# Tile 1's key and value blocks requested ahead of pair 0's gathers, its values turned in SBUF, and the stores and loads of tiles 2 and 3 moved in the queues

### What is the reference?

```python
q = rope(rms(x @ Wq)); k = rope(rms(x @ Wk)); v = x @ Wv
blk = take(block_tables, pos // 16)
k_blocks = k_blocks.at[blk, :, pos % 16, :].set(k)      # new rows go into the cache
v_blocks = v_blocks.at[blk, :, pos % 16, :].set(v)
k_all, v_all = k_blocks[block_tables], v_blocks[block_tables]   # stored as [block, group, offset, dim]
p = softmax(where(allowed_window, q @ k_all.T * 256**-0.5, -inf))
x = x + (p @ v_all) @ Wo
x = x + x_by_channel @ w1[cond]
x = x + x_by_channel @ w2[subj] + side[subj]
gate, up = x @ Wg + x @ Ag @ Bg, x @ Wu + x @ Au @ Bu   # adapter chosen by subj
h = silu(gate) * up
x = x + h @ Wd + h @ Ad @ Bd
```

### What does the change do?

1. Behind the turn of tile 0's values GpSimd now issues the loads of tile 1's values and keys, before pair 0's gathers; they stood behind those gathers.
2. SyncE stores tile 1's keys directly behind the new rows, ahead of the mixer rows and the first weights. Tile 1's values are turned on GpSimd into a second buffer `v_laid1`, and stored by one DMA behind the mixer blocks; that leaves four DMAs with runs of 128 bytes out. The buffer lies over the raw projection weights, so the turn waits for `q_psum`, and ScalarE's split of `b0` waits for the store.
3. Tile 2's loads are issued around that turn, behind pair 0's gathers, and no longer between the two halves of pair 1's gathers; its store comes, as before, behind the gate and up weights, which no longer have tile 1's store ahead of them. Tile 3's loads move to where pair 1's gathers end.

```diff
--- before.py
+++ after.py
@@ -131,7 +131,7 @@
 
 START_ORDER = (
     [("kt", 0), ("qscale", 0), ("scores", 0), ("mask", 1), ("kt", 1), ("den", 0), ("high", "a"), ("high", "g0"),
-     ("scores", 1), ("first", 0), ("pt0", 0), ("prod", 0), ("pt1", 0), ("den", 1), ("gather", 0), ("load", 2), ("gather", 1),
+     ("scores", 1), ("first", 0), ("pt0", 0), ("prod", 0), ("pt1", 0), ("den", 1), ("gather", 0), ("gather", 1), ("load", 3),
      ("low", "a"), ("low", "g0"), ("pv", 0), ("pt0", 1), ("wo", 0), ("high", "b0"), ("pt1", 1), ("mix", 0), ("pv", 1),
      ("xt", 0), ("xf", 0), ("low", "b0"), ("wo", 1), ("high", "u0"), ("low", "u0"), ("mix", 1), ("xt", 1), ("xf", 1),
      ("high", "b1")])
@@ -141,7 +141,7 @@
      ("kt", 0), ("prod", 1), ("scores", 0), ("mask", 1), "gate1", "up1", ("den", 0), "gate2", "up2", ("split", "g1"), "gate3",
      ("split", "u1"), "up3", ("use", "g1"), "gate4", ("pt0", 0), ("use", "u1"), "up4", ("pt1", 0), ("split", "d0"), "gate5",
      ("pv", 0), "up5", ("wo", 0), ("split", "d1"), ("mix", 0), ("kt", 1), "gate6", "up6", ("scores", 1), ("mask", 2), "gate7",
-     ("den", 1), ("gather", 0), ("load", 3), ("split", "ad"), "up7",
+     ("den", 1), ("gather", 0), ("split", "ad"), "up7",
      ("use", "d0"), ("use", "d1"), "down00", ("xt", 0), ("xf", 0), "down01", ("split", "bd"), ("pt0", 1), "down10", ("pt1", 1),
      "down11", ("use", "ad"), "down_lora0", ("pv", 1), ("gather", 1), "down_lora1", ("wo", 1), "tail0", ("mix", 1), "tail1",
      ("xt", 1), ("use", "bd"), "tail2", ("xf", 1)])
@@ -206,7 +206,7 @@
 
 
 
-        (v_laid,), (gu_raw,), (gu_low,) = share([("v_laid", [BK, BLOCK, KH], F32)], [("gu_raw", [P, 2 * KD, FF], F32)], [("gu_low", [P, 2 * KD, FF], F32R)])
+        (v_laid0,), (gu_raw,), (gu_low,) = share([("v_laid0", [BK, BLOCK, KH], F32)], [("gu_raw", [P, 2 * KD, FF], F32)], [("gu_low", [P, 2 * KD, FF], F32R)])
         (b_raw,), (b_low,) = share([("b_raw", [NR, 2 * FF], F32)], [("b_low", [NR, 2 * FF], F32R)])
         (sq0, sq1), (ad_raw,), (ad_low,) = share(
             [("sq0", [P, KHALF * KH], F32), ("sq1", [P, KHALF * KH], F32)],
@@ -219,9 +219,9 @@
         gu_high = sb("gu_high", [P, 2 * KD, FF], F32R)
         (mix_raw,), (first_t,), (d_high,) = share(
             [("mix_raw", [B, 2, T * T], F32)], [("first_t", [P, NG, P], F32)], [("d_high", [P, NF * D], F32R)])
-        (wq_raw, wk_raw, wv_raw, w_vkq), (b_high,) = share(
+        (wq_raw, wk_raw, wv_raw, w_vkq), (v_laid1,), (b_high,) = share(
             [("wq_raw", [P, 2, D], F32), ("wk_raw", [P, D], F32), ("wv_raw", [P, D], F32),
-             ("w_vkq", [P, KD, 512], F32)],
+             ("w_vkq", [P, KD, 512], F32)], [("v_laid1", [BK, BLOCK, KH], F32)],
             [("b_high", [NR, 2 * FF], F32R)])
         (wo_raw,), (ad_high,) = share([("wo_raw", [P, 2, GS, G * HD], F32)], [("ad_high", [P, NF * NR], F32R)])
         a_high = sb("a_high", [P, 2 * KD * NR], F32R)
@@ -289,6 +289,7 @@
         wblk_f = sb("wblk_f", [NW, 1])
         k_raw = early[:, 0:BELEMS]
         v_raw = early[:, BELEMS:2 * BELEMS]
+        v_laid = (v_laid0, v_laid1)
         wr_off = sb("wr_off", [NW, 1])
         wr_d = sb("wr_d", [NW, BLOCK])
         wr_e = sb("wr_e", [NW, BLOCK])
@@ -564,21 +565,27 @@
                 sp.dma_start(gu_raw[:, a * KD:(a + 1) * KD, c], src.rearrange("(k p) f -> p k f", p=P)[:, :, c]
                              ).then_inc(w_in[name], 16)
 
-            def first_rows():
-
-                lo = int(TILE_AT[0])
-                sp.wait_ge(k_in, 16)
+            def store_keys(t):
+
+                lo = int(TILE_AT[t])
+                sp.wait_ge(k_in, 16 * (t + 1))
                 for g in range(G):
                     sp.dma_start(table_rows[lo:lo + TILE_ROWS, g * HD:(g + 1) * HD].rearrange("(p o) d -> p o d", o=BLOCK),
                                  k_raw[:, g * BLOCK * HD:(g + 1) * BLOCK * HD].rearrange("p (o d) -> p o d", d=HD)
-                                 ).then_inc(k_out[0], 16)
-                sp.wait_ge(v_turned, 1)
-                sp.dma_start(table_rows[lo:lo + TILE_ROWS, KH:KV].rearrange("(p o) c -> p o c", o=BLOCK), v_laid[:, :, :]
-                             ).then_inc(v_out[0], 16)
-
-            first_rows()
+                                 ).then_inc(k_out[t], 16)
+
+            def store_values(t):
+
+                lo = int(TILE_AT[t])
+                sp.wait_ge(v_turned, t + 1)
+                sp.dma_start(table_rows[lo:lo + TILE_ROWS, KH:KV].rearrange("(p o) c -> p o c", o=BLOCK), v_laid[t][:, :, :]
+                             ).then_inc(v_out[t], 16)
+
+            store_keys(0)
+            store_values(0)
             new_rows(0)
             new_rows(1)
+            store_keys(1)
             sp.wait_ge(mix_eye, 1)
             for n in range(2):
                 sp.dma_start(mix_rows[n, :, :], mix_raw[:, n, :]).then_inc(mix_out, 16)
@@ -591,11 +598,14 @@
             gate_up("g0", Wg, 0, lower)
             sp.wait_ge(zero_set, 2)
             mix_blocks()
-            for a, src in enumerate((Bg, Bu)):
+            store_values(1)
+
+            def adapter_rows(a, src):
                 sp.dma_start(b_raw[:, a * FF:(a + 1) * FF], src.rearrange("n r f -> (n r) f")).then_inc(w_in[f"b{a}"], 16)
-                if a == 0:
-                    gate_up("u0", Wu, 1, lower)
-                    scatter_rows(1)
+
+            adapter_rows(0, Bg)
+            gate_up("u0", Wu, 1, lower)
+            adapter_rows(1, Bu)
             gate_up("g1", Wg, 0, upper)
             gate_up("u1", Wu, 1, upper)
             scatter_rows(2)
@@ -632,17 +642,33 @@
             pool.memset(first_bd[:, :, :], 0.0).then_inc(zero_set, 1)
             pool.memset(second_bd[:, :, :], 0.0).then_inc(zero_set, 1)
 
-            def load_blocks(t):
-                for dst, src, seen, done in ((k_raw, kb, k_out, k_in), (v_raw, vb, v_out, v_in)):
-                    if t == 1 and done is v_in:
-                        pool.wait_ge(v_turned, 1)
-                    elif t:
-                        pool.wait_ge(seen[t - 1], 16 * G)
-                    pool.indirect_dma_start(dst, None, src.rearrange("n g o d -> n (g o d)"),
-                                            bass.IndirectOffsetOnAxis(ap=blk_i[0:BK, t:t + 1], axis=0)).then_inc(done, 16)
+            def load_keys(t):
+
+                if t:
+                    pool.wait_ge(k_out[t - 1], 16 * G)
+                pool.indirect_dma_start(k_raw, None, kb.rearrange("n g o d -> n (g o d)"),
+                                        bass.IndirectOffsetOnAxis(ap=blk_i[0:BK, t:t + 1], axis=0)).then_inc(k_in, 16)
+
+            def load_values(t):
+
+                if t == 1 or t == 2:
+                    pool.wait_ge(v_turned, t)
+                elif t:
+                    pool.wait_ge(v_out[t - 1], 16 * G)
+                pool.indirect_dma_start(v_raw, None, vb.rearrange("n g o d -> n (g o d)"),
+                                        bass.IndirectOffsetOnAxis(ap=blk_i[0:BK, t:t + 1], axis=0)).then_inc(v_in, 16)
+
+            def turn_values(t):
+
+                pool.wait_ge(v_in, 16 * (t + 1))
+                if t:
+                    pool.wait_ge(q_psum, NPAIR)
+                pool.tensor_copy(v_laid[t][:, :, :].rearrange("p o (g d) -> p o g d", g=G),
+                                 v_raw.rearrange("p (g o d) -> p o g d", g=G, o=BLOCK)).then_inc(v_turned, 1)
 
             pool.wait_ge(blk_ready, 1)
-            load_blocks(0)
+            load_keys(0)
+            load_values(0)
             pool.wait_ge(cond_in, 16)
             pool.wait_ge(subj_in, 16)
             for n, (w, i) in enumerate(((w1, cond_i), (w2, subj_i))):
@@ -651,16 +677,16 @@
             pool.indirect_dma_start(side_b[:, :], None, side,
                                     bass.IndirectOffsetOnAxis(ap=subj_i[:, :], axis=0)).then_inc(side_in, 16)
 
-            pool.wait_ge(v_in, 16)
-            pool.tensor_copy(v_laid[:, :, :].rearrange("p o (g d) -> p o g d", g=G),
-                             v_raw.rearrange("p (g o d) -> p o g d", g=G, o=BLOCK)).then_inc(v_turned, 1)
+            turn_values(0)
+            load_values(1)
+            load_keys(1)
 
             def prepare(n, r):
 
                 t = n // 2
                 pool.wait_ge(place_ready, 1)
                 pool.wait_ge(k_out[t], 16 * G)
-                pool.wait_ge(v_out[t], 16 * G if t else 16)
+                pool.wait_ge(v_out[t], 16 * G if t > 1 else 16)
                 pool.wait_ge(new_out, 32)
                 if t:
                     pool.wait_ge(o_psum, n - 1)
@@ -688,12 +714,15 @@
 
             for r in R:
                 prepare(r, r)
-            load_blocks(1)
+            load_keys(2)
+            turn_values(1)
+            load_values(2)
 
             def pair_steps(order, m):
                 for step in order:
                     if step[0] == "load":
-                        load_blocks(step[1])
+                        load_keys(step[1])
```

(3 more changed lines are left out.)

### What did one profiled run look like?

The page is one execution under the profiler, slowest core; times in us unless marked ns, Lnnn a source line. Parts: engine busy times, 40 slices in busy tenths (PEclk is TensorE's granted clock), DMA queues, the critical chain, the costliest instruction groups (busy, mean ns, idle before and its releaser), DMA issues.

```text
span 242.5 us, 5133 instructions
## 1 busy us (share of the span) xinstructions
PE 210.9 (87%) x2011; PEld 190.9 (79%) x2011; DVE 143.0 (59%) x486; ACT 105.0 (43%) x291; POOL 82.0 (34%) x91
## 2 busy tenths in 40 slices
PE   6998788477778829798999999899999989899995
PEld 6876577365568829697889899898989989799994
DVE  5879885666537575755547755634765553335522
ACT  2543248587322583338334733823463382213210
POOL 3703077446477143005775400477140040000000
PEclk9799999768879995999999999999999999999999
DMA  6987999659948998600279770024200000100001
GB/s 170 285 149 126 295 209 307 157 120 135 252 149 203 182 130 194 71 3 0 74 152 176 118 137 4 0 68 128 69 1 3 3 0 3 43 0 3 0 3 43
DMA packets 60632, 25.25 MB, mean 104 GB/s; under 512 B 51136, under 2 KB 57344, under 8 KB 60032
## 3 DMA queue, kind: packets, MB, share of 16 engines
q1 hardware_dynamic: 56940, 14.07, 28.8%
q0 software_dynamic: 2944, 10.23, 17.5%
q10 hardware_dynamic: 724, 0.62, 0.8%
HBM read 17.83 MB, written 7.08 MB: 103 GB/s over the span
## 4 chain that ended last, share of the span: by engine, by line
PE 49%; DVE 22%; ACT 12%; POOL 6%; issue 6%; DMA 4%; POOLq 1%; DVEq 0%; SPq 0%
PE bank L1476 31%; ACT prob L801 8%; DVE prob L1104 4%; POOL far L669 3%; PE bank L1462 2%; PE bank L1423 2%; PE bank L1442 2%; DVE mask L1012 2%; DMA near<-table_rows,place_i 2%; POOL prob L683 2%; PE bank L1262 2%; PE bank L1456 1%; DMA table_rows<-far_probs 1%; DVE gs L1140 1%; PE bank L1250 1%
## 5 line engine op out<-in xcount | busy, mean ns | idle before, releaser
L683 POOL TENSOR_TENSOR prob<-prob,rden 128x512 f32<-128x512 f32 x16 | 18.0, 1128 | 80.4 <-DVE rden L1116 80.4
L1476 PE MATMUL bank<-xf_high,gu_high 128*128 128x256 f32 x128 | 39.6, 309 | 5.2 <-DVE gu_low L1205 4.3
L801 ACT ACTIVATE prob<-prob,ntop,qscale 128x160 f32<-128x160 f32 x64 | 32.4, 508 | 16.2 <-DVE ntop L1110 16.2
L669 POOL DMA_INDIRECT far<-table_rows,place_i x32 | 31.9, 996 | 21.3 <-DMA table_rows<-far_probs 9.2
L1476 PE MATMUL bank<-xf_low,gu_high 128*128 128x256 f32 x128 | 36.9, 288 | 0.0
L1476 PE MATMUL bank<-xf_high,gu_low 128*128 128x256 f32 x128 | 36.8, 287 | 0.0
L1476 PEld LDWEIGHTS bank<-xf_high,gu_high 128*128 128x128 f32 x128 | 25.1, 196 | 7.3 <-DVE gu_low L1205 4.5
L1140 DVE SCALAR_TENSOR_TENSOR gs<-th,bank 128x256 f32<-128x256 f32 x32 | 13.4, 419 | 24.6 <-ACT th L836 24.1
L836 ACT ACTIVATE th<-bank 128x256 f32<-128x256 f32 x32 | 11.9, 378 | 33.1 <-PE bank L1476 33.1
L1476 PEld LDWEIGHTS bank<-xf_low,gu_high 128*128 128x128 f32 x128 | 25.0, 195 | 0.1
L1476 PEld LDWEIGHTS bank<-xf_high,gu_low 128*128 128x128 f32 x128 | 24.9, 195 | 0.0
(11 more groups left out here) (225 smaller groups left out, 529.9 us busy)
## 6 DMA issues: line engine op xcount, KB each, us to landing
table_rows<-early SPq DMA_DIRECT2D x28, 144.0 KB
table_rows<-far_probs SPq DMA_DIRECT2D x2, 512.0 KB, 4.5
gu_raw<-in_Wg SPq DMA_DIRECT2D x2, 512.0 KB, 5.1
gu_raw<-in_Wu SPq DMA_DIRECT2D x2, 512.0 KB, 6.1
d_raw<-in_Wd SPq DMA_DIRECT2D x2, 512.0 KB, 4.8
out<-xs SPq DMA_DIRECT2D x8, 128.0 KB, 2.2
table_rows<-v_laid SPq DMA_DIRECT2D x1, 576.0 KB
xs<-in_x ACTq DMA_DIRECT2D x1, 512.0 KB, 4.6
```

What stands on the lines that cost most here:

```text
L669: pool.indirect_dma_start(far[r][:, s, :], None, seen, bass.IndirectOffsetOnAxis(ap=far_i[:, GB * n + s:GB * n + s + 1], axis=0)).then_inc ...
L683: pool.tensor_tensor(v, v, over(scale, 2, P), ALU.mult).then_inc(prob_ready, 1)
L801: last = act.activation(v, v, ACT.Exp, bias=ntop[r][:, j:j + 1], scale=qscale[:, n, j:j + 1], accum_out=den[r][:, j:j + 1])
L1476: last = pe.matmul(dst, w[a], x[b], start=start and n == 0, stop=stop and n == 2)
```

### How long did it take before?

| | |
|---|---|
| time, median of 3 | 244.51 us (243.30 to 246.25) |
| the profiled execution's own time / its span | 244.47 us / 242.5 us |
| busy: PE, DVE, ACT, POOL | 87%, 59%, 43%, 34% of the span |
| chain that ended last, by engine | PE 49%, DVE 22%, ACT 12%, POOL 6%, issue 6%, DMA 4% |
| mean granted TensorE clock | 0.951 of full speed |
| DMA | 60632 packets, 25.25 MB, 51136 of them under 512 B |

### What did the forecast say?

The prediction took the kernel, where the change acts, to be bound by DMA and what waits for it. It summed 244.5 + 3.0 (late new rows) - 0.5 (gathers) + 0.5 (second turn) = 247.5 us, 8 times in 10 between 242.5 and 251.5.

### Did it help?

The kernel now needs 3.0% more time.

The changed kernel took 253.56 us (median of four, 250.57 to 254.63) against 244.71 us of the kernel before on the same chip: slower, ratio 1.0303 with a 95% interval of 1.0225 to 1.0382. Timed again beside the experiments it took 251.35 us (median of six, 248.96 to 255.23) against 244.18 us, ratio 1.0255 (1.0178 to 1.0331).

The account below looks back on a forecast made before the run.

Parts of the forecast that it names:

- Direction: Whole kernel: slower by over 1% with chance 0.55, within 1% with 0.25, faster by over 1% with 0.20.
- The new rows land 3 us later: Store of the new rows before pair 0's gathers: tile 1's early loads delay its landing, and the gathers, by 3 us.
- Every microsecond moves this whole stretch: From the new rows through pair 0's gathers to TensorE: each microsecond of later landing moves the whole stretch.
- SyncE's order: Weight loads: claimed to come without tile 1's store ahead of them, a credit within the 0.5 us of gain.
- 0.5 us of gain, as the last gathers land sooner: Pair 0's last gathers, 4.63 us to land: weights moved behind them, 128-byte stores put among them, 0.5 us gained.
- 0.5 us for the second turn: GpSimd just ahead of pair 0's normalisation: the second turn takes 2.17 us, mostly in idle time; 0.5 us added.
- No gain behind it: Pair 1's first gather at 64.09 us: released by TensorE, not a store, so fewer value stores were credited nothing there.

### Why the prediction missed the size

The forecast was 247.5 us, between 242.5 and 251.5 us; the changed kernel took 253.56 us, and 251.35 us when timed again.

The main cause is this. The change requests tile 1's key and value blocks while the new rows are being stored, and that store then lands late. Pair 0's gathers wait for it, and TensorE waits for the gathers. With only the loads moved, the kernel took 247.86 us for 244.09 us; with only the gathers started 7.1 us late and no DMA moved, 248.38 us for 244.18 us. That is about half of the loss of 7 to 9 us measured for the whole change. By the medians the other half comes with the rest of the change, and the traces show two ways for it: SyncE issues the mixer blocks and the first weights behind tile 1's keys, and GpSimd's second turn (its copy that reorders tile 1's values) holds VectorE up. How much each of these is worth was not measured by itself.

All traces side by side, in us from the start of the span; "store" is the one of the second half of the new rows:

| kernel | store issued, took | gathers from | 2nd group's keys turned | first mixer product | first feed-forward product | span |
|---|---|---|---|---|---|---|
| before | 26.5, 3.4 | 30.70 | 46.77 | 51.55 | 69.25 | 242.5 |
| only the gathers late | 25.8, 6.1 | 37.76 | 51.81 | 56.60 | 73.75 | 246.1 |
| only the loads early | 25.4, 10.8 | 37.02 | 52.77 | 59.04 | 76.11 | 247.8 |
| changed, the faster execution | 25.3, 11.7 | 37.74 | 54.90 | 59.69 | 77.18 | 249.7 |
| changed, the slower execution | 27.0, 5.4 | 33.19 | 48.17 | 59.50 | 79.40 | 252.6 |
| changed, key store behind the mixer blocks | 26.5, 9.5 | 36.80 | 51.11 | 58.10 | 75.33 | 247.1 |
| the same, SyncE's wait left ahead | 28.7, 6.2 | 35.66 | 49.94 | 56.19 | 73.21 | 245.3 |
| changed, mixer blocks ahead of the key store, weights behind it | 27.1, 8.1 | 35.99 | 50.72 | 56.00 | 77.04 | 250.3 |

In every trace the lateness at the first feed-forward product (4.0 to 10.2 us) is as large as that at the end of the span or up to 1.6 us larger. So the loss arises ahead of that product, and the new place of tile 3's loads, behind it, adds none.

- **Direction: right.** Slower by over 1% was forecast, with 0.55, and the kernel is 2.5 to 3.0% slower.
- **"The new rows land 3 us later": the mechanism was right, this term of the sum was too small.** The store landed 2.5 and 7.0 us later in the two traces of the changed kernel (at 32.4 and 36.9 us for 29.9 us), and 5.0 to 6.3 us later in the four others with early loads. The estimate took the loads' bytes at the mean rate of 226 GB/s, 5.2 us less 0.8 us, and charged 3 us of that. The traces show another pattern: in five of the six, those with the key load issued at 24.7 to 25.8 us, the store landed 1.0 to 1.8 us after that load had landed, whether it was issued before or after it. In the sixth, the slower execution of the changed kernel, the key load was issued at 27.9 us, 0.9 us behind the store, and the store landed first, 5.4 us after its issue. No run changed the key load's time by itself.
- **"Every microsecond moves this whole stretch", that is, late gathers make all that follows as late: roughly.** Gathers 5.0 to 7.1 us late made the first mixer product 4.4 to 8.1 us late. But of a late start of 7.1 us only 4.2 us reached the end. So the loads by themselves cost 3.8 us where 3.0 us were reckoned, and the larger part of the miss lies in the steps below.
- **SyncE's order was left out: this is a step that failed.** The prediction took it that the weights come without tile 1's store ahead of them, a credit inside its 0.5 us of gain. The change puts tile 1's key store ahead of the mixer rows and of all these weights. The mixer blocks had slack: issued by 35.95 us and first used at 51.55 us. The change used it up, because SyncE waits for tile 1's keys until 35 us and then issues their store for 4.2 to 4.4 us; the last of the blocks went out 15 to 18 us later. In the trace of the slower execution TensorE waited 6.25 us for them, and ScalarE 2.06 and 1.60 us for the first weights; in that of the faster one the blocks landed 4.5 us before they were needed. With the key store moved behind both, the kernel took 249.23 us, and with SyncE's wait left in place 249.32 us. With the mixer blocks put right and only the first weights left behind the key store it took 251.55 us, 2.3 us more than with the store behind both.
- **"0.5 us of gain, as the last gathers land sooner": not held.** The last gather of pair 0 took 3.6 us to land in the trace of the slower execution and 5.81 us in that of the faster one, for 4.63 us before.
- **"0.5 us for the second turn": the wait was wrong.** The prediction looked at GpSimd's own time. The turn took 1.90 us, and GpSimd had that to spare. But VectorE stood meanwhile, in all five traces with this turn. In four of them an instruction of 0.16 us took 1.49 to 2.35 us and ended 0.02 to 0.03 us behind the turn, and in the fifth four instructions took 3.61 us in place of 1.26 us. In two traces (key store behind the mixer blocks, with SyncE's wait gone and with it left) this stands on the chain of waits and makes the second group's scores 2.2 and 1.5 us later; in the two traces of the changed kernel as it is, another wait covered it. No run left the turn out, so its share of the time stays open.
- **No gain behind it: right.** Pair 1's first gather was released by TensorE before. Only the upper halves of the gate and up weights and the second adapter block came earlier, by 1.4 to 4.1 us, and tile 2's store, by 18 to 19 us, and nothing had waited for them.

From the first mixer product to the first feed-forward product passed 17.7 us before, and 17.0 to 17.5 us in five of the other traces. The two exceptions are the slower execution of the changed kernel with 19.9 us, where TensorE stood still from 53.2 to 59.5 us for the mixer blocks, and the kernel with the weights behind the key store with 21.0 us, where ScalarE waited 4.1 us for them. Both traces of the changed kernel show a granted clock of 0.55 between 47 and 64 us, near the lower of its two levels (1.2 of 2.4 GHz), where the kernel before had 0.74. The first twelve feed-forward products took 2.92 us in the slower trace and 2.76 us before, at a granted clock of 0.50 and 0.53, but 1.68 us with the key store behind the mixers, at 1.00. How much of the loss is the clock was not measured by itself.

What stays open: with only the loads early the kernel is 1.6% slower, the whole change 2.5 to 3.0%. With the key store behind the mixers the remaining parts still gave 2.5%; its trace has VectorE's wait for the turn on the chain, which the kernel with only the loads early does not have. But the intervals of all three overlap, and neither the turn nor tile 2's new place was tried alone.

The Trainium skill, on its page "DMA: Bandwidth & Descriptors", section "Issuing engines are not separate DMA queues", says that transfers started by different engines run on the same 16 DMA engines and interleave. This case's trace agrees: a store in SyncE's queue took 5.4 to 11.67 us beside loads in GpSimd's queue, in six traces, and 3.39 and 6.07 us in the two without them. The same page's section "Queues, rings and completion order" adds that the semaphore increment behind a transfer lands only after every earlier write of that DMA engine, across its queues. By that rule a store whose own bytes are written could still be reported late while earlier writes of a load are under way. That the store landed 1.0 to 1.8 us after the key load in five of six traces fits it, but no run here tells this from plain sharing.

### What carries over to other kernels?

An idle engine that could issue a load early is not yet room for it: look at what is being stored on the same DMA engines in that moment, and above all whether the next stage waits for the completion of that store. A transfer in its way can cost more than its share of the bytes at the mean rate: 5.0 to 7.0 us here in five of six traces, where 3 us were reckoned. In an engine that issues in order, read the slack of everything behind a new wait, not of its neighbours alone. An idle stretch of GpSimd is not free for a copy either: look at what VectorE has to do meanwhile. And a chain of waits names the cause of one execution: mending the mixer blocks, which the first trace named, brought the first product back by 1.4 us of 8, because in that execution the gathers were late instead.

### What was not expected of the hardware?

- The second half of the new rows took 5.4 to 11.7 us to land with loads beside it, and mostly landed just behind them, although the DMA engines moved 189 to 238 GB/s from 20 to 30.5 us in these traces, and 226 and 210 GB/s in the two without.
- The time at which the key load leaves moved by 2 us between executions of the same program (25.76 and 27.91 us), and with it the time at which the new rows landed. The first mixer product started within 0.2 us in both, for different reasons.
- While GpSimd copied 72x2048 elements within SBUF, a VectorE instruction stood until the copy ended: 2.35 us for 0.16 us, with the copy from 51.62 to 53.52 us and the instruction from 51.19 to 53.54 us. Not every one did: an instruction that read PSUM, begun 0.07 us into the copy, kept its 0.32 us in both traces of the changed kernel. The kernel before shows it with tile 0's turn (19.38 to 21.55 us): an instruction that takes 0.70 us elsewhere took 1.97 us there.
- The same DMAs were not issued at the same pace. SyncE took 2.8 us for the four DMAs of the adapter weights in the kernel before, 5.9 us in two kernels with tile 1's loads under way, and 2.4 us where it had waited for tile 1's keys first.
